# Graph attention layer on one core: the last scaling of the feed-forward's second norm as a ScalarE activation with a bias column

### Which function is being tuned?

```python
def _layernorm(x, axis=-1, eps=1e-5):
    m = jnp.mean(x, axis=axis, keepdims=True)
    v = jnp.var(x, axis=axis, keepdims=True)
    return (x - m) / jnp.sqrt(v + eps)
...
        h = jax.nn.elu(_gat_heads(enc_inputs, adj, W_heads, a_heads))
        h = jnp.transpose(h, (0, 2, 1, 3)).reshape(B, N, -1)
        out = _gat_heads(h, adj, W_out[None], a_out[None])[:, 0]
        out = jax.nn.elu(out)
        ffn = jnp.maximum(out @ w1 + b1, 0.0) @ w2 + b2
        y = ffn + out
        mu = jnp.mean(y, axis=-1, keepdims=True)
        var = jnp.var(y, axis=-1, keepdims=True)
        return (y - mu) / jnp.sqrt(var + LN_EPS) * ln_gamma + ln_beta
...
    x = _layernorm(x + _L0_gnn_ref(x, adj, ...), axis=-1)
```

### Which lines change?

For all chunks but the last, VectorE computes `shift = -mean * inv_std` (two columns), and ScalarE computes `res = Identity(z * inv_std + shift)` for each half. The first of the two activations stands ahead of ScalarE's `ot_round(c + 1, 1)`, the second behind it. VectorE waits for these activations before it writes `z` anew. The last chunk keeps the VectorE operation.

```diff
--- before.py
+++ after.py
@@ -150,6 +150,7 @@
         std = sb("std", [P, 2, CP])
         inv_std = sb("inv_std", [P, 2, CP])
         eps = sb("eps", [P, 1])
+        shift = sb("shift", [P, CP])
 
         ident = sb("ident", [P, P])
         u_then_batch = sb("u_then_batch", [P, FT * 4 * NH + P], F32R)
@@ -227,7 +228,7 @@
         mean2_done, std2_done, res_done, eps_done = (
             sem("mean2_done"), sem("std2_done"), sem("res_done"), sem("eps_done"))
         stats_done, inv_done = [sem(f"stats_done{k}") for k in range(2)], [sem(f"inv_done{k}") for k in range(2)]
-        scaled, aggr_turn = sem("scaled"), sem("aggr_turn")
+        scaled, aggr_turn, shift_done = sem("scaled"), sem("aggr_turn"), sem("shift_done")
 
         block = ctx.enter_context(nc.Block())
 
@@ -796,6 +797,13 @@
                 act.wait_ge(ready, (c + 1) * CP)
                 act.activation(std[:, k, :], moments[:, k, :, 1], ACT.Sqrt, bias=eps[:, :]).then_inc(done, 1)
 
+            def result_of(c, p):
+                if p == 0:
+                    act.wait_ge(shift_done, c + 1)
+                after(act, store[p], c * 16)
+                act.activation(res[:, p, :], z[:, p, :], ACT.Identity, bias=shift[:, p:p + 1],
+                               scale=inv_std[:, 1, p:p + 1]).then_inc(res_done, 1)
+
             def ff_iteration(c, par, first, last):
                 second = isinstance(c, int) and c == 1
                 if second:
@@ -824,8 +832,11 @@
                     t_round(LAST, LAST % 2, 0)
                 else:
                     deviation(c - 1, 1, mean2_done, std2_done)
+                    result_of(c - 1, 0)
                 if not last:
                     ot_round(c + 1, 1)
+                if not first:
+                    result_of(c - 1, 1)
 
             def wo_round(k):
                 act.wait_ge(wo_in[k // HALF], 16)
@@ -1137,7 +1148,7 @@
                 nc.vector.reciprocal(inv_std[:, k, :], std[:, k, :]).then_inc(inv_done[k], 1)
                 dve.wait_ge(inv_done[k], c + 1)
 
-            def norms(c, rest1, rest2):
+            def norms(c, rest1, rest2, final=False):
 
                 for p in range(CP):
                     dve.wait_ge(y_ps_done, c * CP + p + 1)
@@ -1152,6 +1163,7 @@
                 for p in range(CP):
 
                     dve.wait_ge(mean_done, c * CP + p + 1)
+                    after(dve, res_done, (c - 1) * CP + p + 1)
                     stt(z[:, p, :], y[:, p, :], moments[:, 0, p, 0:1], gamma_row[:, :], ALU.subtract,
                         ALU.mult).then_inc(scaled, 1)
                 if first_of(c):
@@ -1167,7 +1179,10 @@
                 if rest2:
                     ot_rest(c + 2, 0)
                 inverse(c, 1, std2_done)
-                for p in range(CP):
+                if not final:
+                    stt(shift[:, :], moments[:, 1, :, 0], -1.0, inv_std[:, 1, :], ALU.mult, ALU.mult)\
+                        .then_inc(shift_done, 1)
+                for p in range(CP if final else 0):
                     after(dve, store[p], c * 16)
                     dve.wait_ge(mean2_done, c * CP + p + 1)
                     ts(res[:, p, :], z[:, p, :], moments[:, 1, p, 0:1], inv_std[:, 1, p:p + 1],
@@ -1217,7 +1232,7 @@
                 logits2_of(LAST, LAST % 2, p)
             dve.wait_ge(row_in, 64)
             chunks(dve, ff_iteration)
-            norms(LAST, False, False)
+            norms(LAST, False, False, final=True)
 
 
         @block.gpsimd
```

### What did one profiled run look like?

The page is one execution under the profiler, slowest core; times in us unless marked ns, Lnnn a source line. Parts: engine busy times, 40 slices in busy tenths (PEclk is TensorE's granted clock), DMA queues, the critical chain, the costliest instruction groups (busy, mean ns, idle before and its releaser), DMA issues.

```text
span 2144.3 us, 42398 instructions
## 1 busy us (share of the span) xinstructions
PE 2104.6 (98%) x13670; PEld 1893.7 (88%) x13670; DVE 1603.3 (75%) x3311; ACT 997.8 (47%) x2287; POOL 960.5 (45%) x1018
## 2 busy tenths in 40 slices
PE   6999999999999999999999999999999999999997
PEld 3899899999999999999999999999999978889896
DVE  4877777777777777777777777777777669999998
ACT  4544444444444444444444444444444444444343
POOL 3533333333333333333333333333333247777776
PEclk8999999999999999999999999999999999999999
DMA  8011111111111111111111111111111224333332
GB/s 291 30 40 41 40 39 39 39 39 39 39 41 41 41 39 39 39 39 39 39 39 39 39 40 42 40 39 39 39 39 40 74 78 138 123 133 132 127 137 89
DMA packets 73862, 134.05 MB, mean 63 GB/s; under 512 B 8672, under 2 KB 8800, under 8 KB 73824
## 3 DMA queue, kind: packets, MB, share of 16 engines
q1 hardware_dynamic: 73824, 133.57, 18.8%
HBM read 99.98 MB, written 33.55 MB: 62 GB/s over the span
## 4 chain that ended last, share of the span: by engine, by line
PE 91%; DVE 2%; POOL 2%; issue 1%; DMA 1%; ACT 0%; POOLq 0%; SPq 0%; DVEq 0%; ACTq 0%
PE h_ps L479 11%; PE h_ps L480 11%; PE h_ps L478 11%; PE t_ps L495 11%; PE t_ps L494 11%; PE t_ps L496 10%; PE h_ps L582 3%; PE t_ps L596 3%; PE h_ps L584 3%; PE h_ps L583 3%; PE t_ps L598 2%; PE t_ps L597 2%; PE x_ps L462 1%; PE x_ps L461 1%; PE h_ps L462 1%; PE h_ps L461 1%
## 5 line engine op out<-in xcount | busy, mean ns | idle before, releaser
L1259 POOL TENSOR_TENSOR h_lo<-h_full,h_hi 128x256 fp32r<-128x256 f32 x512 | 402.9, 787 | 1002.6 <-ACT h_hi L779 993.0
L478 PE MATMUL h_ps<-g_hi,wh_hi 128*128 128x256 f32 x2048 | 584.1, 285 | 0.6 <-DVE h_full L1066 0.5
L480 PE MATMUL h_ps<-g_hi,wh_lo 128*128 128x256 f32 x2048 | 577.8, 282 | 0.0
L479 PE MATMUL h_ps<-g_lo,wh_hi 128*128 128x256 f32 x2048 | 576.5, 281 | 0.0
L1064 DVE TENSOR_SCALAR h_full<-h_full 128x256 f32<-128x256 f32 x512 | 249.4, 487 | 387.8 <-ACT h_full L744 386.0
L478 PEld LDWEIGHTS h_ps<-g_hi,wh_hi 128*128 128x128 f32 x2048 | 387.9, 189 | 35.5 <-DVE h_full L1066 1.1
L479 PEld LDWEIGHTS h_ps<-g_lo,wh_hi 128*128 128x128 f32 x2048 | 387.4, 189 | 30.3
L495 PE MATMUL t_ps<-wo_lo,h_hi 128*128 128x512 f32 x1024 | 405.9, 396 | 0.0
L494 PE MATMUL t_ps<-wo_hi,h_hi 128*128 128x512 f32 x1024 | 405.7, 396 | 0.0
L496 PE MATMUL t_ps<-wo_hi,h_lo 128*128 128x512 f32 x1024 | 400.3, 391 | 0.0
L480 PEld LDWEIGHTS h_ps<-g_hi,wh_lo 128*128 128x128 f32 x2048 | 387.1, 189 | 0.0
(11 more groups left out here) (163 smaller groups left out, 3879.4 us busy)
## 6 DMA issues: line engine op xcount, KB each, us to landing
x_dup<-in_x SPq DMA_DIRECT2D x248, 128.0 KB, 2.5
attn<-in_x_t SPq DMA_DIRECT2D x64, 256.0 KB, 2.8
mid<-o_buf SPq DMA_DIRECT2D x64, 256.0 KB, 2.0
o_in<-mid SPq DMA_DIRECT2D x32, 512.0 KB, 3.7
x_again<-in_x SPq DMA_DIRECT2D x32, 512.0 KB, 4.3
out<-res SPq DMA_DIRECT2D x64, 256.0 KB, 2.0
wt_raw<-in_w_heads_t SPq DMA_DIRECT2D x4, 1024.0 KB, 9.2
wh_raw<-in_w_heads SPq DMA_DIRECT2D x4, 1024.0 KB, 16.8
```

Source lines behind the costliest of these rows:

```text
L478: mm(to, w_hi, g_hi[:, h, ft, :], start=ft == 0, stop=False)
L479: mm(to, w_hi, g_lo[:, h, ft, :], start=False, stop=False)
L480: last = mm(to, w_lo, g_hi[:, h, ft, :], start=False, stop=ft == FT - 1)
L1259: tt(h_lo[:, v % RING, :], h_full[:, v % RING, :], h_hi[:, v % RING, :].bitcast(F32), ALU.subtract)\
```

### What were the times without the change?

| quantity | before |
| --- | --- |
| time, median of 3 runs (lowest to highest) | 2145.04 us (2144.02 to 2146.37) |
| profiled execution: its own time / its span | 2146.03 us / 2144.3 us |
| granted TensorE clock, share of full speed | 0.993 |
| busy, whole span: PE / DVE / ACT / POOL | 98% / 75% / 47% / 45% |
| busy in 1800 to 1900 us: PE / DVE / ACT / POOL | 100.00 / 92.48 / 42.91 / 74.44 us |
| busy in 1900 to 2000 us: PE / DVE / ACT / POOL | 100.00 / 92.83 / 41.67 / 74.96 us |

### What was predicted before the run?

TensorE was taken to set the pace of the feed-forward loop, with VectorE very close behind. From 2145.0 us, 2.3 to 3 us were subtracted, giving about 2142.4 us, range 2140.0 to 2145.2.

### What happened to the run time?

The kernel needs nearly the same time, 0.21% more.

The changed kernel took 2149.54 us (median of 14 runs, 2147.99 to 2151.22) where the kernel before took 2145.20 us beside it (14 runs): a ratio of 1.0021, 95% interval 1.0013 to 1.0029. It is slower by about 4.3 us; 2142.4 us was predicted, and the time lies outside the range.

A forecast was written before the change was run, and what follows sets the result against it.

The forecast's parts named there:

- the size of the shift: VectorE, feed-forward loop: the new two-column operation that replaces the scaling of 2.10 us a chunk was put at 0.2 us.
- the remainder ready 0.7 us earlier than before: VectorE's split remainder ot_lo would end at 1902.6 instead of 1903.29 us, so TensorE's wait for it goes.
- A second term: VectorE's reciprocal of the second norm: its start relative to TensorE tacitly taken as unchanged, at no cost.
- A smaller size that failed: ScalarE: each new activation of the final scaling was put at 0.60 us, the time of the rounding L792.
- VectorE's chain: Scalings, next addition and remainder delay TensorE's first product of the next chunk: 0.08 us a chunk, 2.3 us over 28.
- The rival that the prediction named: ScalarE: Identity needs another function table than Sqrt, a 1.28 us load, about 2161 us; chance of slower 0.05.
- The second activation delayed nothing: ScalarE: the second new activation comes after the rounding and the remainder, so it was claimed to delay nothing.
- the tail stays as it was: End of the kernel: keeps its VectorE scaling and starts at the last matmul as before, no change in time.

### Why was the prediction wrong?

**The cause of the slowdown.** TensorE's `hidden` product of a chunk needs the remainder `ot_lo` of that chunk's input. VectorE makes it once ScalarE has made the rounded part. The change put an activation ahead of ScalarE's rounding of the next chunk's second half, and that activation waits for a two-column VectorE operation, the shift, which ran beside GpSimd's additions and took 0.53 to 1.12 us. In every other chunk the remainder behind the rounding came too late for TensorE, and the mean period of a chunk rose from 12.09 to 12.30 us. Three runs show it, beside the changed kernel's 2149.5 us: with the rounding put ahead of both activations the kernel took 2145.2 us, with a shift of 0.158 us (one input in PSUM) and the order untouched 2144.8 us, and with GpSimd's additions cut to 8 columns 2144.8 us, where the shift took 0.160 us; the kernel before took 2144.9 us beside them. Either link undone, the 4.3 us are gone.

**The step that failed** is the size of the shift, "which I put at 0.2 us". From it the prediction had the remainder ready 0.7 us earlier than before. The number is right for the operation alone (0.16 us) and wrong in its place, where the shift took 0.64 or 1.10 us in turn. From the start of the reciprocal of the second norm to the end of the remainder it was 3.67 us in the kernel before, about 3.0 us by the prediction's working (1899.62 to 1902.6), and 3.44 us in the chunks with the long shift; with the short shift it was 2.50 us.

A second term was put at nothing without a reason: that VectorE reaches this reciprocal as early, against TensorE, as before. In the chunks with the long shift TensorE is ready for `hidden` 3.34 us after the start of the reciprocal, where it was 3.82 us in the kernel before. So the remainder came 0.2 us sooner after the reciprocal and was wanted 0.5 us sooner. The run with the short shift has nearly the same lateness (3.26 us) and loses nothing ahead of `hidden`, so the shift decides. No run took the lateness away.

The trace of the kernel before already held the warning: the scaling of VectorE, 128 x 512, takes 0.54 us in the last chunk, after GpSimd's last addition, and 1.09 us on average, as a row of its source (minimum, median and maximum in ns) and one of the groups (busy us, mean ns) show:

```profile
L1173 DVE TENSOR_SCALAR res<-z,moments,inv_std x64: 543/996/1514, 1766.6 to 2141.0; 128x512 f32<-128x512 f32 x64
```

```profile
L1173 DVE TENSOR_SCALAR res<-z,moments,inv_std 128x512 f32<-128x512 f32 x64 | 67.4, 1092 | 5.9 <-DVE inv_std L1137 5.8
```

A mean twice the minimum (543 ns) is a sign that something holds the operation up, and whatever replaces it at that moment can be held up too. The Trainium skill, page "SBUF — State Buffer", section "Who interferes with whom", states that a VectorE instruction with two SBUF inputs contends with a GpSimd instruction that reads SBUF, and that the loser blocks until the other has finished. The trace agrees: the shift of 1.10 us, with both inputs in SBUF, ended within 0.01 us of the addition that had started before it, and with one input in PSUM it took 0.158 us beside the same additions.

**A smaller size that failed** is the activation, which the prediction put at the 0.60 us of the rounding. It took 0.81 us. A plain copy of the same 128 x 512 shape between SBUF tiles takes 0.632 us (median in the first loop), and the new activation reads a scale column and a bias column besides. The Trainium skill, page "ScalarE: Activation LUTs", section "What ACT_TABLE_LOAD costs", gives about 93 ns for each such column operand. The trace agrees: the difference here, 0.810 minus 0.632, is 0.178 us for two. By itself this did no harm: with the short shift and the activation still ahead of the rounding the kernel took 2144.8 us.

**What was right.** The prediction said that VectorE's chain costs TensorE about 0.08 us a chunk, 2.3 us in all. With the rounding first and, besides, the first half's remainder moved ahead of VectorE's aggregations, TensorE's period is 12.02 us against 12.09: 0.07 us a chunk, and the kernel took 2141.1 us, 0.9983 (0.9974 to 0.9992) of the kernel before. The gain exists, but it is not the whole of the 3.7 us: 29 chunks of 0.07 us make 2.0 us. About 1.1 us more lie where the prediction had nothing: TensorE's first wait of 0.5 us for a remainder behind a scaling is gone, and the tail is 0.6 us shorter. The rest is within the interval. The rival that the prediction named, a second function table, was not it: the table is loaded once in the loop in either kernel. The second activation delayed nothing that the trace shows: ScalarE waits for TensorE behind it, 1.96 us in one chunk read. That the tail stays as it was does not hold: from the start of the last `result` matmul it is 11.6 instead of 12.2 us.

**What the prediction left out.** Taking the scaling from VectorE opened a new wait: TensorE's transposes of the second half wait for the remainder of the first half in every other chunk (7.0 us of weight-load waits in 15 times, where the kernel before had one of 1.1 us). This ate the gain of the version with the rounding first (12.13 us a chunk, 2145.2 us), and moving that remainder earlier removed it (12.02 us, 2141.1 us). In the changed kernel itself it was not the cause: with only that move it still took 2148.7 us, and TensorE lost the time ahead of `hidden` instead. Why the first half's remainder comes late was read from the trace only. In those chunks the two second scalings of `z` on VectorE take 2.24 us instead of 1.61, each begun while GpSimd makes a `hid_lo`, and this stays with the additions cut short (2.23 us); no run took `hid_lo` away, so this cause is not shown.

**The sum closes.** From the first `hidden` matmul to the start of the last `result` matmul the loop grew from 391.8 to 396.0 us. Over the steady chunks the changed kernel lost 5.3 us (29 chunks of the second addition of `y`: 1782.82 to 2138.31 against 1782.71 to 2132.91 us). Ahead of them it gained 1.4 us (1782.82 minus 1741.8 against 1782.71 minus 1740.3). Of this, 0.5 us is TensorE's wait for the remainder behind the first scaling, which is gone. The other 0.9 us is a shorter wait for `hid_lo` (1.11 to 0.25 us) behind a store of the first loop, for which ScalarE waited 1.60 us in the kernel before and 0.55 us here. The kernel before with only a remainder moved waited 0.57 us there, so these 0.9 us are not put down to the change. Another 0.3 us lie at the end, where that addition starts 0.5 instead of 0.8 us after the last matmul does: 5.3 - 1.4 + 0.3 = 4.2 us. Without the 0.9 us, and with the 0.6 us by which the tail is shorter, the change costs 4.5 us, near the 4.3 us of the medians.

### What carries over to other kernels?

Before work is moved to an engine with room, look at what stands behind it in that engine's queue: an engine busy 42% of the time can still delay the pacemaker if a waiting instruction is put ahead of one that feeds it. Put new work behind the instruction that feeds the bottleneck; this one swap turned 2149.5 into 2145.2 us. And price an operation by its own duration beside its neighbours: a row whose mean is twice its minimum may be held up by them, and a tiny operation in the same place can pay the same wait, here up to 1 us.

### What was not expected of the hardware?

- A VectorE operation on 2 columns took 0.16 us alone and up to 1.12 us beside a GpSimd addition of 512 columns. The reciprocal with one input, started with the same addition at 1902.28 us, took 0.15 us.
- A small move can cost much: moving one remainder of 0.68 us ahead of two aggregations of 0.25 us in all made the kernel before 36 us slower (2181.1 against 2144.8 us). Each chunk took 1.25 us longer. VectorE then waited 1.22 us a chunk for the standard deviation from ScalarE, where it had waited for almost none, and its scaling, now begun 0.07 us after a GpSimd addition, took 1.5 us in the median instead of 1.0. With the scaling on ScalarE and the rounding first, the same move was a gain of 4.1 us (2145.2 to 2141.1 us, each beside its own runs of the kernel before).
